# Row loads for column loads, whole x quarters and a new order of calls in a one-core ViT block

## The edit

Loads: the two transfers per x unit (one per colour channel) become one whole transfer in which the partitions run over channel and patch row together, and the evacuation's access pattern follows. The second half of the token weights moves from ScalarE's queue to SyncE's, ahead of x units 1 and 2; the broadcast of the token bias and of the token norm moves to SyncE's queue too. Twenty column loads (one 4-byte element per partition) become four row loads into one partition; TensorE turns them into columns, and VectorE copies these out.

Order: the token weights are centred in three parts, each evacuated by itself, with x unit 1 turned before the third. The lists of all four compute engines are reordered from end to end. The zero matmuls at the start go from 14 + 4 to 6 + 4 + 3, those within the list of calls from 59 to 36.

```diff
# SyncE
-                    for ch in range(2):
-                        src = x[i:i + QI, ch].rearrange("n (a b) w -> n a (b w)", a=GRID)
-                        sp.dma_start(x_in[ch * DR:(ch + 1) * DR, n, :], src).then_inc(l_x[n], 16)
+                    src = x[i:i + QI, 0:2].rearrange("n c (a b) w -> n (c a) (b w)", a=GRID)
+                    sp.dma_start(x_in[:, n, :], src).then_inc(l_x[n], 16)
             load_x(0)
             sp.dma_start(tokw_a[:], tok_w[0:P, :]).then_inc(l_tokw[0], 16)
+            sp.dma_start(tokw_b[0:DR, :], tok_w[P:D, :]).then_inc(l_tokw[1], 16)
             load_x(1)
             load_x(2)
-            for dst, src in ((cq_a[:, D:D + 1], ln_b[0:P]), (cq_b[0:DR, D:D + 1], ln_b[P:D]),
-                             (lnw_col[:, 0:1], ln_w[0:P]), (lnw_col[0:DR, 1:2], ln_w[P:D])):
-                sp.dma_start(dst, column(src)).then_inc(l_col, 16)
...
-            for dst, src in ((mnw_col, mn_w), (mnb_col, mn_b)):
-                for r in range(P // DH):
-                    sp.dma_start(dst[r * DH:(r + 1) * DH, :], column(src)).then_inc(l_mn, 16)
# ScalarE
-            a.dma_start(tokw_b[0:DR, :], tok_w[P:D, :]).then_inc(l_tokw[1], 16)
-            a.dma_start(tokb_bc[:], tok_b.partition_broadcast(P)).then_inc(l_tokb, 16)
+            for i, src in enumerate((ln_b, ln_w)):
+                a.dma_start(ln_row[:, i * D:(i + 1) * D], row(src)).then_inc(l_row, 16)
+            for i, src in enumerate((mn_w, mn_b)):
+                dst = mn_row[:, i * P:(i + 1) * P].rearrange("o (r d) -> o r d", d=DH)
+                a.dma_start(dst, src.partition_broadcast(P // DH).rearrange("(o r) d -> o r d", o=1)).then_inc(l_row, 16)
...
-            act.wait_ge(s["wT"], 1)
             for i in range(3):
-                ins = a.copy(tokwT[:, 2 * i:2 * i + 2, :], ps[:, 5 + i, 0:2 * D].rearrange("p (a d) -> p a d", a=2))
-            ins.then_inc(s["wT_evac"], 1)
+                act.wait_ge(s["wT"], i + 1)
+                a.copy(tokwT[:, 2 * i:2 * i + 2, :],
+                       ps[:, 5 + i, 0:2 * D].rearrange("p (a d) -> p a d", a=2)).then_inc(s["wT_evac"], 1)
# VectorE
+            def columns():
+                dve.wait_ge(s["col_mm"], 1)
+                v.tensor_copy(cq_a[:, D:D + 2], ps[:, 2, 0:2])
+                v.tensor_copy(cq_b[0:DR, D:D + 2], ps[0:DR, 2, 2:4])
+                tick(v.tensor_copy(mn_col[:], ps[:, 2, 4:6]), "columns")
# TensorE
-            fill_in(3, 14)
+            def turn_rows():
+                pe.wait_ge(l_row, 64)
+                for i, (lo, n) in enumerate(((0, P), (D, P), (P, DR), (D + P, DR))):
+                    m.transpose(ps[0:n, 2, i:i + 1], ln_row[:, lo:lo + n], ident[0:1, 0:1])
...
+            fill_in(3, 6)
             pe.wait_ge(s["const"], 1)
+            turn_rows()
+            fill_in(3, 4)
             x_turn(0, 0)
             x_turn(0, 1)
-            fill_in(3, 4)
+            fill_in(3, 3)
...
+            centre_tokw(0)
+            centre_tokw(1)
             x_turn(1, 0, xe0=1)
             x_turn(1, 1, xe1=1)
+            centre_tokw(2)
...
             turn_xq(7, xqT_ev=7)
-            ffn_out(4, z2_done=4, nm_done=4, p_done=8, warm=(0, 2))
-            ffn_gate(7, silu_f=7)
+            ffn_out(4)
+            ffn_gate(7, silu_f=7, warm=(2, 4))
+            ffn_up(7, yf_done=7)
             turn_z(5, z2_done=5, nm_done=5)
-            ffn_up(7, yf_done=7)
-            ffn_out(5, p_done=8, warm=(0, 4))
-            turn_z(6, z2_done=6, nm_done=6, warm=(5, 3))
-            ffn_out(6, p_done=8, warm=(0, 3))
-            turn_z(7, z2_done=7, nm_done=7, warm=(5, 3))
-            ffn_out(7, p_done=8, warm=(0, 5))
+            ffn_out(5)
+            turn_z(6, z2_done=6, nm_done=6)
+            ffn_out(6)
+            turn_z(7, z2_done=7, nm_done=7)
+            ffn_out(7)
```

More of the change, by code:

```diff
@@ L118, in vit_block @@
         gate1 = sb("gate1", [P, 2, TPH * H])
+        rows = gt[0:1].rearrange("p g j n -> p (g j n)")
+        ln_row, mn_row = rows[:, 0:2 * D], rows[:, 2 * D:2 * D + 2 * P]
         an = sb("an", [P, 2, 2 * P])
@@ L174, in evac_x, with row @@
                 half = slice(e // 2 * 2 * P, (e // 2 + 1) * 2 * P)
-                ins = copy(xT[:, g, u:u + 3:2, half].rearrange("p c (n w) -> p w c n", w=GRID),
-                           ps[:, u, :].rearrange("p (w c n) -> p w c n", w=GRID, c=2))
+                ins = copy(xT[:, g, u:u + 3:2, half].rearrange("p c (n a w) -> p w n c a", a=GRID, w=GRID),
+                           ps[:, u, :].rearrange("p (w n c a) -> p w n c a", w=GRID, c=2, a=GRID))
             ins.then_inc(s[("xe0", "xe1")[u]], 1)
-        def column(ap):
-            return ap.rearrange("(p o) -> p o", o=1)
+        def row(ap):
+            return ap.rearrange("(o d) -> o d", o=1)
         block = ctx.enter_context(nc.Block())
@@ L319, in _ @@
             token_rstd(1)
+            token_gain(2)
+            token_rstd(2)
             residual_bias(0)
+            h_rstd(1)
             residual_bias(1)
[L322 to L325, removed]
             token_gain(3)
             residual_bias(2)
-            residual_bias(3)
             h_rstd(2)
+            token_rstd(3)
             token_gain(4)
             token_rstd(4)
+            residual_bias(3)
             residual_bias(4)
@@ L338, in _ @@
             token_gain(6)
+            residual_bias(5)
+            h_rstd(5)
+            residual_bias(6)
+            h_rstd(6)
             token_gain(7)
-            residual_bias(5)
             token_rstd(7)
-            residual_bias(6)
-            h_rstd(5)
-            h_rstd(6)
             residual_bias(7)
@@ L352, in _ @@
             head_rstd(3)
-            block_roots(2)
             gain_mid(0)
             mid_roots(0)
+            block_roots(2)
             head_rstd(4)
+            head_rstd(5)
+            gain_mid(1)
+            gain_mid(2)
+            block_roots(3)
             mid_roots(1)
[L358 to L361, removed]
             head_rstd(6)
+            block_roots(4)
             mid_roots(2)
-            block_roots(4)
             last_rstd(0)
             head_rstd(7)
-            mid_roots(3)
-            last_rstd(1)
             block_roots(5)
@@ L371, in _ @@
             gain_mid(3)
+            last_rstd(1)
+            mid_roots(3)
+            mid_roots(4)
             gain_mid(4)
+            block_roots(7)
             last_rstd(2)
-            mid_roots(4)
-            block_roots(7)
             gain_mid(5)
@@ L575, in last_square @@
                              accum_out=c(t, SS6)).then_inc(s["ss6"], 1)
+            x_evac(2, 0)
             token_var(0)
-            x_evac(2, 0)
             x_evac(3, 0)
+            x_evac(4, 0)
             token_var(1)
             abs_win()
-            x_evac(4, 0)
-            wq_evac()
             token_var(2)
             h_evac(0)
-            token_var(3)
[L587 to L592, removed]
+            abs_wout()
+            wq_evac()
+            round_win()
+            v_evac(0)
+            qk_exp(0)
+            h_evac(1)
+            cast_win()
+            token_var(3)
             qk_exp(1)
@@ L596, in _ @@
             v_evac(1)
-            cast_win()
+            round_wout()
+            x_evac(5, 0)
             qk_exp(2)
-            round_wout()
+            v_evac(2)
+            cast_wout()
             h_evac(3)
-            cast_wout()
-            v_evac(2)
-            qk_exp(3)
             token_var(5)
@@ L606, in _ @@
             gate_tanh(0)
+            h_evac(4)
             wout_evac()
-            h_evac(4)
+            qk_exp(3)
+            win_evac()
             gate_params(0)
-            token_var(7)
             qk_exp(4)
@@ L613, in _ @@
             v_evac(3)
[L614 removed]
             h_evac(5)
             v_evac(4)
+            gate_end(0)
+            token_var(7)
             h_evac(6)
[L618 removed]
+            qk_exp(5)
             v_evac(5)
[L620 removed]
             qk_exp(6)
             o_square(0)
[L623 removed]
             v_evac(6)
             o_square(1)
[L626 removed]
+            h_evac(7)
             gate_tanh(1)
@@ L630, in _ @@
             attn_square(0)
-            gate_params(1)
             qk_exp(7)
             an_evac(1)
-            gate_sin(1)
+            gate_params(1)
+            v_evac(7)
             an_evac(2)
+            attn_square(1)
             quant_in(0)
             o_square(3)
-            attn_square(1)
-            gate_end(1)
             xq_evac(0)
-            attn_square(2)
+            gate_sin(1)
             swish(0)
             quant_in(1)
+            gate_end(1)
+            attn_square(2)
@@ L644, in _ @@
+            mid_square(0)
             xq_evac(1)
-            mid_square(0)
             o_square(4)
+            an_evac(3)
+            quant_mid(0)
             quant_in(2)
+            o_square(5)
             swish(1)
-            an_evac(3)
-            o_square(5)
+            attn_square(3)
```

(297 more changed lines are left out.)

192 lines of the change are left out of this document (69 added, 123 removed).

## What the kernel has to compute

```python
h = ln(patches(x) @ W.T + b) * ln_w + ln_b              # token embedding, 768 -> 192
# attention block (12 heads of 16, sequence 16 per image)
q, k, v = split(ln(h) * aw + ab) @ Wqkv + bqkv
gate = sigmoid(tanh(amp_s * amp_c * cos(ph_s - ph_c)) * temp)   # from silu(h @ Wb1) @ Wb2
q_f, k_f = elu(q) + 1, elu(k) + 1
out = (q_f . cumsum(k_f v^T (1 + gate))) / (q_f . cumsum(k_f) + 1e-6)
h = ln(h + (ln(out) * mn_w + mn_b) @ Wproj + bproj)     # ln(out) per head
# quantised feed-forward, 192 -> 2 x 512 -> 192
up, g = split(bitlinear(h, w_in, g_in))                 # int8-like rows, ternary weights
h = ln(h + bitlinear(silu(g) * up, w_out, g_out))
```

## Where the time went without the edit

| | |
|---|---|
| median of two runs | 139.82 us |
| time of the profiled execution | 137.9 us |
| span of the profiled execution | 135.8 us |
| mean granted TensorE clock | 0.979 |
| PE busy | 115.4 us (85%) |
| DVE busy | 96.6 us (71%) |
| ACT busy | 85.2 us (63%) |
| POOL busy | 69.1 us (51%) |
| DMA packets under 512 B | 1,809 of 6,181 |
| chain that ended last | PE 66%, ACT 13%, issue 10%, DMA 5%, DVE 3% |

### One profiled run, no edit

One profiled execution on the slowest core, in us unless ns is written; L12 is line 12 of the kernel. 1 busy time (PEld: TensorE's weight loads), 2 busy tenths in 40 slices (PEclk: granted clock), 3 DMA queues, 4 the chain that ended last, 5 costly groups with the idle time before them and its releaser, 6 DMA issues.

```text
span 135.8 us, 4472 instructions
## 1 busy us (share of the span) xinstructions
PE 115.4 (85%) x1710; PEld 85.5 (63%) x1719; DVE 96.6 (71%) x327; ACT 85.2 (63%) x199; POOL 69.1 (51%) x97
## 2 busy tenths in 40 slices
PE   6729989999999999999899997769598999676760
PEld 2228979999889867786669774556465554342330
DVE  5727078878998779876966798669496989666631
ACT  3002064339978677497634799677689889968630
POOL 7800003237653234643093825986999788636211
PEclk9995999999999999999999999999999999999996
DMA  3899983593000000000000000000000010001000
GB/s 92 209 323 222 227 233 69 89 341 86 0 0 5 0 0 2 2 5 5 7 0 5 5 5 5 0 5 5 0 5 5 29 34 29 0 0 58 29 29 29
DMA packets 6181, 7.45 MB, mean 55 GB/s; under 512 B 1809, under 2 KB 4657, under 8 KB 6162
## 3 DMA queue, kind: packets, MB, share of 16 engines
q1 hardware_dynamic: 5842, 6.69, 18.3%
q10 hardware_dynamic: 224, 0.30, 1.1%
q0 software_dynamic: 96, 0.20, 1.0%
HBM read 6.39 MB, written 0.79 MB: 53 GB/s over the span
## 4 chain that ended last, share of the span: by engine, by line
PE 66%; ACT 13%; issue 10%; DMA 5%; DVE 3%; SPq 0%; POOLq 0%; POOL 0%; ACTq 0%; DVEq 0%
PE ps L1338 12%; PE ps L1293 6%; PE ps L1466 6%; DMA x_in<-in_x_dram 5%; PE ps L1452 4%; PE ps L1306 3%; PE ps L1369 3%; PE ps L1370 3%; PE ps L1527 2%; PE ps L1378 2%; ACT zqT L567 2%; PE ps L1322 2%; PE ps L1321 2%; ACT L499 2%; PE ps L1483 2%
## 5 line engine op out<-in xcount | busy, mean ns | idle before, releaser
L1293 PE MATMUL ps<-fill 128*128 128x512 bf16 x73 | 20.9, 407 | 4.8 <-DVE st L1053 1.5
L292 POOL TENSOR_TENSOR RO<-VO,neg_half 128x12 f32<-128x12 f32 x8 | 18.1, 2271 | 8.3 <-DVE VO L990 8.3
L1338 PE MATMUL ps<-tokwT,xT 128*128 128x192 f32 x96 | 16.9, 327 | 0.5 <-ACT tokwT L410 0.5
L1338 PEld LDWEIGHTS ps<-tokwT,xT 128*128 128x128 f32 x96 | 15.7, 190 | 1.0 <-ACT tokwT L410 0.7
L1293 PEld LDWEIGHTS ps<-fill 128*128 128x128 bf16 x77 | 7.3, 102 | 12.2 <-issue 2.5
L270 POOL TENSOR_TENSOR yw<-y,tlnw_bc 128x192 f32<-128x192 f32 x8 | 4.5, 562 | 20.5 <-DVE y L815 17.8
L305 POOL TENSOR_TENSOR x_in<-yf,gout_bc 128x512 f32<-128x512 f32 x8 | 10.3, 1285 | 1.6 <-DVE yf L1022 1.6
L279 POOL TENSOR_TENSOR h<-st,half_pow 128x2 f32<-128x2 f32 x8 | 5.8, 727 | 8.3 <-DVE st L827 8.2
L175 ACT COPY xT<-ps 128x512 f32<-128x512 f32 x4 | 4.3, 1086 | 9.0 <-PE ps L1306 8.8
L297 POOL TENSOR_TENSOR st<-st,root_pow 128x3 f32<-128x3 f32 x8 | 7.0, 875 | 5.2 <-DVE st L974 5.2
L1306 PE MATMUL ps<-ident,x_re 128*128 128x128 f32 x48 | 6.4, 274 | 3.7 <-DVE x_re L770 3.7
(11 more groups left out here) (241 smaller groups left out, 335.2 us busy)
## 6 DMA issues: line engine op xcount, KB each, us to landing
x_in<-in_x_dram SPq DMA_DIRECT2D x8, 256.0 KB, 7.7
x_in<-in_x_dram SPq DMA_DIRECT2D x2, 512.0 KB, 9.1
win_s<-in_L_ffn_w_in_dram SPq DMA_DIRECT2D x1, 768.0 KB, 4.9
out_dram<-y SPq DMA_DIRECT2D x8, 96.0 KB, 1.6
tokw_a<-in_L_tok_W_dram SPq DMA_DIRECT2D x1, 384.0 KB, 7.9
wr_a<-in_L_attn_Wqkv_dram SPq DMA_DIRECT2D x1, 288.0 KB
wout_a<-in_L_ffn_w_out_dram SPq DMA_DIRECT2D x1, 256.0 KB, 5.4
gout_bc<-in_L_ffn_g_out_dram SPq DMA_DIRECT2D x1, 256.0 KB, 4.9
```

What stands on the lines that cost most here:

```text
L292: g.tensor_tensor(RO[:, t % 2, :], VO[:, t % 2, :], neg_half[:], ALU.pow).then_inc(s["ro"], 1)
L1293: m.matmul(ps[:, bank, 0:FILL], fill[:, 0:P], fill[:], start=True, stop=True)
L1338: ins = m.matmul(ps[:, 2 + t % 2, 0:D], xT[:, g, k, o:o + P], tokwT[:, k, :], start=(k == 0), stop=(k == KC - 1))
```

## A guess before measuring

TensorE was taken to bound the kernel up to about 60 us, hand-overs between engines after that. A start gain of 1.5 to 2 us plus perhaps 1 us later gave about 3 us off 139.82: 136.8 us, range 133.8 to 140.2.

## Timing with the edit

New time over old: 1.015, so slower.

| | before | changed |
|---|---|---|
| median of all | 140.12 us (10 runs) | 142.51 us (11 runs) |
| lowest to highest | 138.32 to 149.08 us | 140.43 to 144.88 us |
| ratio, 95% interval | | 1.015 (1.008 to 1.022) |
| profiled execution, its span | 137.9, 135.8 us | 140.43, 138.6 us |
| mean granted clock | 0.979 | 0.966 |

The account below looks back on a forecast made before the run.

Parts of the forecast that it names:

- TensorE bounds the kernel up to about 60 us: Start to about 60 us: an earlier start is worth its full length; after that, hand-overs between engines set the end.
- the 1 us that was to come back at the end: Before last products: removing zero matmuls of 1.25, 0.59 and 0.81 us, together with the new order, returns perhaps 1 us.
- the rival outcome of about 142 us: Whole kernel: some 4 us lost against 2 won; chance of slower by over 2% was put at 0.14.
- a few waits in the middle: Middle of the kernel: waits added by the new order, part of the some 4 us lost; not sized alone.
- the fall of the clock: After the last gate product: without zero matmuls TensorE's clock falls and last turns and products of 0.35 to 0.53 us double.
- 0.7 us for one issue less: At the start: the first x transfer is issued once instead of twice, one issue being 0.66 us.
- 0.3 us for one zero matmul less: At the start: one of four zero matmuls is dropped, saving about 0.3 us.
- 0.4 us of the wait for ScalarE's copies: After the centring: of a 1.25 us wait only about 0.4 us is won, as an x turn moves onto TensorE's path.
- up to 1 us for less crowded transfers: At the start: removing twenty transfers of 4-byte elements from the same engines saves up to 1 us.
- The slow first pairs of the centring: Token-weight centring at the start: first four pairs stay at 0.64 us, the rest at 0.33 us, since TensorE idles before x.

## Review

### Why the prediction was wrong

The forecast was 136.8 us, 2.2% below the 139.82 us known then; measured were 142.51 against 140.12 us in the medians and a ratio of 1.015, so 1.5% slower. The main cause is the new order of calls. With the new loads and start but the old lists of calls the kernel took 137.03 us (the kernel before took 137.78 and 138.85 us beside it) and its first attention product started at 65.42 us; with the new lists that product started at 69.33 us behind the new start and at 69.51 us behind the old one, against 65.57 us in the kernel before.

1. The forecast said that TensorE bounds the kernel up to about 60 us, so that an earlier start there is worth its full length. The premise was true of the old lists, where TensorE was busy for 14.99 of 15 us from 30 to 45 us. The forecast carried it over to lists that it had not costed. In the new ones TensorE is busy for 13.51 us of that stretch, since an x turn at 42.33 us waits 1.44 us until VectorE has read a sum out of the PSUM bank that the turn writes. Moving that one VectorE call (`wout_mean`) up by four calls, two query-key turns among them, with nothing else changed, brought the first attention product from 69.33 to 67.54 us and the time to 138.01 us, level with the kernel before beside it (137.78 and 138.85 us). This is the step that failed: the sum put the new order at nothing ahead of the attention and counted it only in the 1 us that was to come back at the end; as a cost it stood only in the rival outcome of about 142 us, as "a few waits in the middle". That rival came near the measured time, but by luck in part: its waits were there, while its other half, the fall of the clock, was not the loss (4 below).

2. About 2.1 us of the 3.9 us between 65.42 and 69.33 us are left when that wait is removed (67.54 against 65.42 us), and for them the cause is read from the traces alone. From the first embedding to the first attention product TensorE then takes 49.53 us and is busy for 48.09 of them; with the old lists behind the same start it takes 47.54 us and is busy for 46.62. So 0.5 us is more standing, with a wait of 0.94 us for ScalarE's evacuation against one of 0.55 us for VectorE, and 1.5 us is more busy time. The new lists have five zero matmuls in this stretch, of which the trace has three, with 0.97 us together; the old lists have none. They stand right behind a turn whose evacuation the next product needs, so part of them may only fill a wait that the new order makes. No run took these 2.1 us apart.

3. The forecast summed the start as 0.7 us for one issue less, 0.3 us for one zero matmul less, 0.4 us of the wait for ScalarE's copies and up to 1 us for less crowded transfers, 1.5 to 2 us. The x load did come 2.2 us earlier, but TensorE had been given the row turns ahead of the first x turn and waited for their loads until 8.28 us, and four zero matmuls of 1.82 us stood behind the row turns, still ahead of the x turn. The new start alone was worth 0.15 us at the first attention product and 0.6 us at the last product, less than two traces of the same calls differ by (0.7 us). With the row turns moved behind the first x turns, the first x turn went from 10.55 to 7.23 us, the last product came 2.3 us earlier, and the time was 138.01 us too. The forecast named the removed column loads and forgot that the rows that replace them are now waited for on the same path. The slow first pairs of the centring, forecast to stay, took 0.33 us each from the first pair in the profiled execution; there it was the first x turn that was slow, 1.71 us against 1.06 us before.

4. The forecast said that the zero matmuls before the last products mostly covered waits, so that their removal and the new order together bring back perhaps 1 us. The direction held, and 2.3 us came back: from the last attention product to the last product it takes 28.7 us, against 31.0 us with the old lists. Zero matmuls are the smaller part of it: with 18 of them put back into the last five calls, the last three tiles took 10.22 instead of 9.65 us, although the granted clock was then 0.91 instead of 0.51 after 129 us. So the rival outcome was wrong about the clock. It did fall, and the last product took 0.83 us, but that cost less than the zero matmuls. Against 3.8 us lost before the first attention product and 1.0 us within the attention, 2.3 us are not enough: 3.8 + 1.0 - 2.3 is the 2.5 us by which the last product slid.

### What to carry to other kernels

When every engine's list is reordered, cost the lists before the loads: look for each call that frees a buffer and ask what now stands ahead of it on its engine, because a read of 0.3 us put behind a few turns can stop the engine that bounds the stage. A load that is made smaller still needs a place in the waiting order; a tiny row that is waited for until 8.28 us, ahead of the first use of a transfer that was there at 6.41 us, gives the whole gain away. And undo parts one by one: a change that moved the last product by a net 2.5 us held a loss of 3.8 us ahead of the attention, 2.3 us given back behind it, and an earlier x load of which next to nothing arrived.

### What was not expected of the hardware

Four row loads of at most 0.8 KB, issued from ScalarE's queue between 0.8 and 3.0 us, held TensorE until 8.28 us, while the 512 KB x load issued at 0.8 us let VectorE start at 6.41 us. Small did not mean early beside a full set of DMA engines (busy share 0.96 or more from 3 to 8 us).

TensorE pauses amid the short attention matmuls with no releaser in the profile: 1.85 us in the changed kernel, 1.58 us with the mean's call moved up, 2.13 us with the mean's call and the row turns both moved. In all six kernels with the new lists the pause comes after 58 or 59 of the fourth attention product's 96 matmuls, at any time from 79.3 to 84.2 us; the two kernels with the old lists have no pause in that product. Windows of the changed kernel (busy PE, PEld, DVE, ACT, POOL, clock, DMA share, GB/s):

```profile
82.00:84.00 2.00, 2.00 (x110) 1.62 (x110) 1.81 (x7) 1.12 (x5) 0.75 (x1) 1.00 0.03 8
84.00:86.00 2.00, 0.21 (x24) 0.11 (x13) 1.31 (x7) 0.48 (x2) 0.85 (x1) 1.00 0.00 0
```

In the window before the pause the only transfer is one 16 KB packet of the instruction queue, at about 83.6 us. From 80 to 90 us:

```profile
DMA packets 2, 0.03 MB, mean 3 GB/s; under 512 B 0, under 2 KB 0, under 8 KB 0
...
q8 instruction: 2, 0.03, 1.2%
```

These two packets are all that moved in that stretch, and the second, at about 87.4 us, is followed by no such pause. The Trainium skill, "Runtime: NRT & Kernel Launch", section "Instruction fetch mechanics", says that instructions are refilled in blocks of 16 KiB and that the cost is mostly hidden. The size agrees with this trace. That the pauses are such refills is only argued from their fixed place in the list of calls and from the packet ahead of them; the packet without a pause speaks against a simple rule, and no run tested it.
